# Aggregating before the feature product, and a redrawn prologue, in a two-layer graph kernel

## The chip, the cores and the metric

The kernel runs on one core of a Trainium2 chip. Time is device time in microseconds, as the median of several runs; one further execution was taken by the hardware profiler. The engines are called as the profile calls them: PE (matrix products; PEld its weight loads), DVE (VectorE), ACT (ScalarE), POOL (GpSimd) and SP (SyncE, whose queue here issues all transfers).

## The reference, cut to what matters

Sixteen graphs of 512 nodes and 128 features pass two layers, each followed by a residual and a layer norm.

```python
# layer 0
adj_hat = adj + eye(N);  d = sum(adj_hat, -1) ** -0.5
H = matmul(d[:, None] * adj_hat * d[None, :], x)
x1 = layernorm(x + relu(H @ W0.T + b0))
# layer 1: a 1x1 and a 17-tap convolution along the nodes, a message sum, a GRU cell
h = relu(bn1(conv1(x1)));  x_conv = relu(bn2(conv2(h)) + x1)
s = x1 @ w_se.T + b_se;    A = exp(-dist(s, s))      # reweighted messages
x_nmp = A @ relu(x1 @ w_msg.T + b_msg)
out = layernorm(x1 + gru([x_conv, x_nmp], x1))       # r, z, n gates
```

In the kernel A is multiplied by the adjacency: `em` (the exponentials) times `adjT`, called the mask below. The product with the 17 taps is done on four phases of the signal, in nine groups of taps named A1 to C3; B1, B3, B2, A2 and C2 are sums of the loaded taps.

## The kernel before

Graphs go in pairs: pair 0 is computed by a prologue and eight bodies follow, each of which finishes one pair and starts the next. Every engine has its own list of work, written out by hand; semaphores connect them. "Graph 0" and "graph 1" are the two of a pair. The text counts pairs and bodies from 0, so body 0 holds the first layer of pair 1.

The body's order on PE: the nine tap groups in five parts (`conv2`), between them the distance products (`distance`, L445) that feed `exps` on ACT (L717), which the mask on DVE follows (L974); then the features times W0 for the next pair (`first_layer_in`, L339), `gather` of graph 0 (L452), the adjacency products of both graphs (`first_layer_adj`, L350, 16 products of 128x128 each), `gather` of graph 1, then the gates of graph 0, between which the next pair's x1 is transposed (L372), put through `conv1` and through the message weights. In the trace a float32 product has two rows of records, so L350 stands as x32 for one graph. Products in halves (hi and lo, L331 to L333) have one record each.

First layer, as it is before: the product with W0 goes first, DVE scales it by `dinv` (`scale_in`, L861) into `yd`, PE multiplies by `adjT`, DVE adds `yd` (the identity's part, L870), scales and adds the bias, adds x, and takes the norm's statistics; POOL takes the power (L1256), DVE the shift (L856), ACT the norm (L595). Sums of rows of `adjN` on ACT (`degree`, L616) give `deg`, and POOL gives `dinv` from it. The loads of `adjT` for the next pair wait for this pair's mask, since they share the buffer; those of `adjN` for the row sums before them. `x1_lo` (L889) gives the low half of x1 that `conv1` waits for.

The prologue: graph 1's rows go into four idle tiles (`second_rows`); PE sums taps for B1, B3 and B2 (`tap_sum`, L360), POOL for C2 and A2 (L1277, L1278); ACT makes the high half of each group of taps (`weights_hi`, L621) and DVE the low half (`weights_lo`, L1194), and both make the signal's halves (`sig_h`, `sig_l`). `spare_products` keep PE busy where it would wait. At the end the last body has no next pair, and DVE, ACT and POOL work alone after the last gate.

Of the kernel before, what the change touches and what calls it, by code (L numbers as in the profile page):

```python
# [20 lines left out]
ALU = mybir.AluOpType  # L21
# [55 lines left out]
def gnn_kernel(nc, t, out):  # L77
    ctx = ExitStack()
    with ctx:
# [30 lines left out]
        xT = two("xT", [P, N])  # L110
# [48 lines left out]
        w2, w2_a2 = tap_tiles(early, 0, TAPS), tap_tiles(early, TAPS, GT)  # L159
# [7 lines left out]

        X1_BANK, MSG_BANK, Y1_BANK, ADJ_BANK, Y_BANK = (4, 5), (4, 5), (0, 2), (4, 5), (4, 5)
        SPARE_BANK = 1
        SUMMED = {"B2": (0, (0, 1, 2, 3)), "B1": (2, (0, 2)), "B3": (3, (1, 3))}  # L170
# [5 lines left out]
        def bank(i):  # L176
# [9 lines left out]
        adjN_in, adjN_half, adjN_second = sem("adjN_in"), sem("adjN_half"), sem("adjN_second")  # L186
# [4 lines left out]
        xN_in = [sem(f"xN_in{s}") for s in range(2)]  # L191
        out_stored = [sem(f"out_stored{s}") for s in range(2)]

        deg_ok, dinv_ok, y_mm, yd_ok, l0_mm, sum_ok, z_ok, y0_ok = (sem(x) for x in (
            "deg_ok dinv_ok y_mm yd_ok l0_mm sum_ok z_ok y0_ok").split())
# [23 lines left out]
        whole_taps = dict(B2=(summed("B2"), 1.0), B1=(summed("B1"), 1.0), B3=(summed("B3"), -1.0), A2=(w2_a2, 1.0),  # L219
# [9 lines left out]
        TAP_ORDER = ("A1", "A3", "B1", "B3", "B2", "C2", "A2", "C1", "C3")  # L229
# [26 lines left out]
        def _(sync):  # L256

            def load_features(pair, s, reuse):
                g = bass.ds(pair * 2 + s, 1)
                if reuse:  # L260
                    sync.wait_ge(y_mm, after(pair - 1, s))
                sync.dma_start(xT[s][:], t["xT"][g].rearrange("a p n -> p (a n)")).then_inc(xT_in[s], 16)
# [16 lines left out]

            def store(pair, s):  # L280
                sync.wait_ge(out_ok, after(pair, s))
                sync.dma_start(out[bass.ds(pair * 2 + s, 1)].rearrange("a (b p) d -> p (a b) d", p=P), outN[s][:]).then_inc(out_stored[s], 16)

            def body(pair, par, first=False, last=False):
                if not last:
                    load_degrees(pair + 1, 0, True)
                    for s in range(2):
                        load_features(pair + 1, s, True)
                        load_nodes(pair + 1, s, True)
                    load_degrees(pair + 1, 1, True)  # L290
                    load_edges(pair + 1, 0, True)
                    load_edges(pair + 1, 1, True)
                if not first:
                    store(pair - 1, 0)
                    store(pair - 1, 1)
# [5 lines left out]
            load_features(0, 0, False)  # L301
# [3 lines left out]
            for b in range(NB):  # L305
                sync.dma_start(second_rows[b][:, 0:N], second[:, b]).then_inc(adjN_second, 16)
            load_features(0, 1, False)
# [3 lines left out]
            load_edges(0, 1, False)  # L311
            load_nodes(0, 1, False)
            sync.wait_ge(adjN_second, 16 * NB)
# [14 lines left out]
        def _(pe):  # L328
# [6 lines left out]
            def first_layer_in(pair, s):  # L335

                pe.wait_ge(xT_in[s], loaded(pair))
# [1012 lines left out]
```

## Time and profile before

| | |
|---|---|
| median of 3 runs | 444.52 us (443.9 to 444.54) |
| the profiled execution | 442.81 us, its span 441.0 us |
| PE | 422.5 us busy, 96% of the span |
| DVE | 351.8 us, 80% |
| ACT | 258.6 us, 59% |
| POOL | 111.2 us, 25% |
| read from memory | 44.05 MB, 109 GB/s over the span |

The span is what the profile covers; 1.81 us of the profiled execution lie around it. Sums below are made against the span, and a difference is carried to the median as it stands.

### The profile page before, as it was taken

The numbers are of one execution on the slowest core, as the hardware profiler recorded it, in microseconds if no ns is written. First come the engines' busy times: TensorE is split into PE (matmuls) and PEld (weight loads), VectorE is DVE, ScalarE is ACT, GpSimd is POOL, SyncE is SP. The second block draws the span as 40 slices with busy tenths as digits, with TensorE's granted clock in tenths as the row PEclk, the third lists the DMA queues.
The fourth block names the chain that finished last, engine by engine and source line by source line (L and its number), as shares of the span: only waits on it lengthen the run. The fifth ranks groups of instructions, "written<-read, shape, count | busy, mean of one in ns | idle before, by whom it ended". The sixth has DMA issues, their size and how long they took to land.

```text
span 441.0 us, 7585 instructions
## 1 busy us (share of the span) xinstructions
PE 422.5 (96%) x2661; PEld 352.7 (80%) x2661; DVE 351.8 (80%) x907; ACT 258.6 (59%) x526; POOL 111.2 (25%) x113
## 2 busy tenths in 40 slices
PE   8998889999999999999999999999999999999992
PEld 6757767899878987899878988899878988789581
DVE  2477967898779977899878987799778988699745
ACT  3366753756556772757646672766737573765533
POOL 1240100414032240324122150323213150321213
PEclk9999999999999999999999999999999999999996
DMA  8960280206710094204810084203911071000101
GB/s 301 349 210 2 96 311 0 74 0 221 234 48 25 7 324 124 74 0 166 290 48 26 0 307 149 72 1 110 315 64 38 0 276 60 0 1 1 48 1 48
DMA packets 37350, 48.74 MB, mean 111 GB/s; under 512 B 1600, under 2 KB 18624, under 8 KB 37184
## 3 DMA queue, kind: packets, MB, share of 16 engines
q1 hardware_dynamic: 37312, 48.25, 31.8%
q8 instruction: 21, 0.34, 0.3%
q14 instruction: 17, 0.14, 0.1%
HBM read 44.05 MB, written 4.19 MB: 109 GB/s over the span
## 4 chain that ended last, share of the span: by engine, by line
PE 82%; DVE 5%; DMA 4%; ACT 3%; issue 2%; SPq 1%; POOL 1%; DVEq 0%; POOLq 0%; ACTq 0%
PE ps L331 16%; PE ps L332 15%; PE ps L333 15%; PE ps L350 12%; PE ps L452 10%; PE ps L392 3%; DMA adjT<-in_adjT 3%; PE ps L339 2%; PE ps L372 2%; PE ps L360 2%; PE ps L515 1%; PE ps L402 1%; PE ps L445 1%; ACT adjN L616 1%; DMA adjN<-in_adjN 1%
## 5 line engine op out<-in xcount | busy, mean ns | idle before, releaser
L331 PE MATMUL ps<-sig_h,w2h 128*128 128x256 f32 x320 | 92.8, 290 | 1.2 <-DVE sig_l L908 1.0
L332 PE MATMUL ps<-sig_l,w2h 128*128 128x256 f32 x320 | 90.8, 284 | 0.0
L333 PE MATMUL ps<-sig_h,w2l 128*128 128x256 f32 x320 | 90.7, 283 | 0.0
L1256 POOL TENSOR_TENSOR rstd<-rstd,neg_half 128x4 f32<-128x4 f32 x32 | 47.3, 1478 | 138.1 <-DVE rstd L851 134.4
L350 PEld LDWEIGHTS ps<-yd,adjT 128*128 128x128 f32 x512 | 58.4, 192 | 7.1 <-DVE yd L861 3.9
L331 PEld LDWEIGHTS ps<-sig_h,w2h 128*128 128x128 f32 x320 | 60.7, 190 | 3.9 <-issue 2.7
L595 ACT ACTIVATE xN<-xN,shift,rstd 128x128 f32<-128x128 f32 x64 | 26.4, 484 | 62.3 <-DVE shift L856 61.8
L350 PE MATMUL ps<-yd,adjT 128*128 128x128 f32 x512 | 58.8, 275 | 2.1 <-DVE yd L861 1.9
L332 PEld LDWEIGHTS ps<-sig_l,w2h 128*128 128x128 f32 x320 | 60.4, 189 | 0.3
L333 PEld LDWEIGHTS ps<-sig_h,w2l 128*128 128x128 f32 x320 | 60.5, 189 | 0.0
L452 PE MATMUL ps<-em,msg 128*128 128x512 f32 x128 | 57.4, 592 | 0.0
L616 ACT ACTIVATE adjN<-adjN 128x513 f32<-128x513 f32 x60 | 37.0, 621 | 20.1 <-DMA adjN<-in_adjN 20.1
L452 PEld LDWEIGHTS ps<-em,msg 128*128 128x128 f32 x128 | 23.2, 190 | 23.4 <-issue 23.4
L717 ACT ACTIVATE em<-ps 128x2048 f32<-128x2048 f32 x16 | 29.9, 1871 | 16.7 <-PE ps L445 16.7
L1283 POOL TENSOR_TENSOR gate_tiles<-gate_tiles,x1T 128x512 f32<-128x512 f32 x16 | 23.9, 1496 | 58.6 <-DVE gate_tiles L1037 53.4
L1256 POOL TENSOR_TENSOR dinv<-deg,neg_half 128x4 f32<-128x4 f32 x16 | 16.5, 1034 | 84.7 <-ACT adjN L616 84.7
L974 DVE TENSOR_TENSOR em<-em,adjT 128x2048 f32<-128x2048 f32 x16 | 36.6, 2289 | 1.2 <-ACT em L717 0.5
L595 ACT ACTIVATE mixed<-ps,shift,rstd 128x128 f32<-128x128 f32 x60 | 21.6, 457 | 5.5 <-DVE shift L856 5.5
L331 PE MATMUL ps<-x1h,whhh 128*128 128x512 f32 (+1 forms) x49 | 23.8, 485 | 0.4 <-DVE nml L1018 0.4
L1013 DVE SCALAR_TENSOR_TENSOR xcl<-gc,xch 128x512 fp32r<-128x512 f32 x16 | 16.5, 1065 | 8.9 <-ACT xch L724 8.9
L1018 DVE TENSOR_TENSOR nml<-ps,nmh 128x512 fp32r<-128x512 f32 x16 | 11.0, 686 | 15.8 <-ACT nmh L729 15.8
L1272 POOL TENSOR_TENSOR near<-hP 128x132 f32<-128x132 f32 x16 | 11.3, 707 | 35.5 <-ACT hP L640 35.5
(157 smaller groups left out, 927.6 us busy)
## 6 DMA issues: line engine op xcount, KB each, us to landing
adjT<-in_adjT SPq DMA_DIRECT2D x16, 1024.0 KB, 7.2
adjN<-in_adjN SPq DMA_DIRECT2D x14, 1024.0 KB, 5.7
xT<-in_xT SPq DMA_DIRECT2D x16, 256.0 KB, 5.6
xN<-in_xN SPq DMA_DIRECT2D x16, 256.0 KB, 2.6
out<-mixed SPq DMA_DIRECT2D x16, 256.0 KB, 2.4
em<-in_w2T SPq DMA_DIRECT2D x1, 1088.0 KB, 10.1
adjN<-in_adjN SPq DMA_DIRECT2D x2, 512.0 KB, 3.8
gate_tiles<-in_staged SPq DMA_DIRECT2D x1, 576.0 KB, 9.2
```

Of the source, the lines that this page charges most:

```text
L331: nc.tensor.matmul(o, wh, parts[0], start=start, stop=False)
L332: nc.tensor.matmul(o, wh, parts[1], start=False, stop=False)
L333: return nc.tensor.matmul(o, wl, parts[0], start=False, stop=stop)
L350: mm = nc.tensor.matmul(bank(ADJ_BANK[s])[:, nb * D:(nb + 1) * D], adjT[s][:, mb, nb * P:(nb + 1) * P], yd[s][:, mb, :], start=mb == 0 and ...
L452: mm = nc.tensor.matmul(bank(GATHER_BANK[s]), msg[:, s, b, 0:D], em[s][:, b, :], start=b == 0, stop=b == NB - 1)
L595: i = nc.scalar.activation(out_[:, b, :], src[:, b, :], ACT.Identity, bias=sh[:, b:b + 1], scale=rs[:, b:b + 1])
L616: i = nc.scalar.activation(adjN[:, b, :], adjN[:, b, :], ACT.Copy, accum_out=deg[s][:, b:b + 1])
L717: nc.scalar.activation(em[s].rearrange("p a b -> p (a b)"), ps[:, 4:8, :].rearrange("p a b -> p (a b)"), ACT.Exp, scale=2.0).then_inc(exp_ ...
L974: nc.vector.tensor_tensor(em[s], em[s], adjT[s][:], ALU.mult).then_inc(em_ok, 1)
L1013: nc.vector.scalar_tensor_tensor(natural(xcl[s][:]), gc[:, :, s, :].rearrange("p r i -> p i r"), 0.0, natural(xch[s][:].bitcast(FP32)), AL ...
L1256: nc.gpsimd.tensor_tensor(out_, src, neg_half[:, 0:out_.shape[1]], ALU.pow).then_inc(done, 1)
L1283: nc.gpsimd.tensor_tensor(kept[s], kept_factor[s], x1T[par][s], ALU.mult).then_inc(kept_ok, 1)
```

## The change

From pair 1 on the adjacency is applied first, to x scaled by `dinv`: `scale_in` reads `xN` instead of the product with W0, four products of 128x512 a graph take the place of sixteen of 128x128 and give the aggregate transposed, ACT copies it out (`aggT`, in the place of `xT`), and four products with W0 follow (`aggregate_through`). The added identity, which DVE used to add as `yd`, is now added by POOL to the four diagonal blocks of `adjT` (`add_self_loops`); after the products a transfer puts the loaded blocks back, before the mask reads them (`restore_edges`). `xT` is loaded for pair 0 only. In the body the degree pass goes ahead of `exps` of graph 0, `out_norm` goes behind the copies of the aggregate, the mask of graph 1 goes ahead of the second norm of graph 1, and the hidden part of the n gate goes ahead of x1's transposes. In the prologue graph 1's adjacency comes in four pieces with a semaphore each, B2 is summed by POOL, POOL makes graph 0's far signals and the mixed signals, the taps lie elsewhere in `em` (so that `exps` of graph 0 waits for the groups up to A2 only), and groups A3 and B3 move back.

```diff
-        w2, w2_a2 = tap_tiles(early, 0, TAPS), tap_tiles(early, TAPS, GT)
+        w2_a2, w2_b2 = tap_tiles(early, 0, GT), tap_tiles(early, GT, GT)
+        w2 = tap_tiles(early, NB * N // D - 1, TAPS)
...
-        TAP_ORDER = ("A1", "A3", "B1", "B3", "B2", "C2", "A2", "C1", "C3")
+        TAP_ORDER = ("A1", "B1", "B2", "B3", "C2", "A2", "A3", "C1", "C3")
...
+            def restore_edges(pair, s):
+
+                sync.wait_ge(l0_mm, after(pair, s))
+                edges = t["adjT"][bass.ds(pair * 2 + s, 1)]
+                sync.dma_start(self_loops[s], bass.AP(tensor=edges.tensor, offset=edges.offset, ap=[[N, P], [P * N + P, NB], [1, P]])).then_inc(restored[s], 16)
...
                     load_edges(pair + 1, 0, True)
                     load_edges(pair + 1, 1, True)
+                    restore_edges(pair + 1, 0)
                 if not first:
                     store(pair - 1, 0)
+                if not last:
+                    restore_edges(pair + 1, 1)
...
+            def aggregate(pair, s):
+
+                pe.wait_ge(loops_ok, after(pair - 1, s))
                 pe.wait_ge(yd_ok, after(pair, s))
...
+                for mb in range(NB):
+                    mm = nc.tensor.matmul(bank(ADJ_BANK[s]), yd[s][:, mb, :], adjT[s][:, mb, :], start=mb == 0, stop=mb == NB - 1)
                 mm.then_inc(l0_mm, 1)
+
+            def aggregate_through(pair, s):
+                pe.wait_ge(agg_ok, after(pair - 1, s))
+                for b in range(NB):
+                    mm = nc.tensor.matmul(bank(Y_BANK[s])[:, b * D:(b + 1) * D], aggT[s][:, b * P:(b + 1) * P], w0T, start=True, stop=True)
+                mm.then_inc(y_mm, 1)
...
+            def aggregate_out(pair, s):
+                act.wait_ge(l0_mm, after(pair, s))
+                nc.scalar.activation(aggT[s][:], bank(ADJ_BANK[s]), ACT.Copy).then_inc(agg_ok, 1)
...
                 if first:
-                    act.wait_ge(w_lo, CONV2_WEIGHTS)
+                    act.wait_ge(w_lo, (up_to("A2"), CONV2_WEIGHTS)[s])
...
+                else:
                     new_state(pair - 1, 1)
-                exps(pair, 0, first)
-                if not last:
-                    degree(pair + 1, 0)
+                    if not last:
+                        degree(pair + 1, 0)
+                    exps(pair, 0, False)
...
+                    dve.wait_ge(xN_in[s], loaded(pair))
+                    source = xN[s][:]
...
+            def add_self_loops(pair, s):
+
+                pool.wait_ge(adjT_in[s], (loaded(pair), loaded(pair - 1))[s])
+                nc.gpsimd.tensor_tensor(self_loops[s], self_loops[s], ident.unsqueeze(1).to_broadcast([P, NB, P]), ALU.add).then_inc(loops_ok, 1)
...
+                pool.wait_ge(far_taps, 2)
+                nc.gpsimd.tensor_tensor(w2_b2, w2_a2, w2_c2, ALU.add).then_inc(far_taps, 1)
```

The order on PE in body 0, from the end of the tap products (`em,msg` is `gather`; `yd,adjT` and `adjT,yd` the adjacency products; `first_weights,xN0` the transposes of x1). Before:

```order
L339 MATMUL ps<-first_weights,xT0 128x128 x4
L339 MATMUL ps<-first_weights,xT1 128x128 x4
L452 MATMUL ps<-em,msg 128x512 x4
L350 MATMUL ps<-yd0,adjT0 128x128 x16
L350 MATMUL ps<-yd1,adjT1 128x128 x16
L452 MATMUL ps<-em,msg 128x512 x4
...
L372 MATMUL ps<-first_weights,xN0 128x128 x4
```

And in the changed kernel:

```order
L479 MATMUL ps<-em,msg 128x512 x4
L373 MATMUL ps<-adjT0,yd0 128x512 x4
L373 MATMUL ps<-adjT1,yd1 128x512 x4
L379 MATMUL ps<-first_weights,xT0 128x128 x4
L479 MATMUL ps<-em,msg 128x512 x4
L379 MATMUL ps<-first_weights,xT1 128x128 x4
...
L399 MATMUL ps<-first_weights,xN0 128x128 x4
```

The products with W0 (x4, on xT) have moved from ahead of the first gather to behind the aggregates, one of them behind the second gather.

The order on DVE in body 0 (`em,adjT` is the mask, `w2l`, `wihl` and `whhl` the low halves of weights, `yd` the scaled input of the first layer). Before:

```order
L974 TENSOR_TENSOR em<-em,adjT0 128x2048
L984 SCALAR_TENSOR_TENSOR gate_tiles<-ps,bn_fac,gate_tiles 128x512
L974 TENSOR_TENSOR em<-em,adjT1 128x2048
L1005 SCALAR_TENSOR_TENSOR gc<-ps,bn_fac,gc 128x512
L1007 TENSOR_TENSOR gc<-gc,gate_tiles 128x512
L1194 SCALAR_TENSOR_TENSOR wihl<-gate_tiles,wihh 128x768
L1194 SCALAR_TENSOR_TENSOR whhl<-gate_tiles,whhh 128x384
L1005 SCALAR_TENSOR_TENSOR gc<-ps,bn_fac,gc 128x512
L1007 TENSOR_TENSOR gc<-gc,gate_tiles 128x512
L861 TENSOR_TENSOR yd0<-ps,dinv0 128x512
L861 TENSOR_TENSOR yd1<-ps,dinv1 128x512
```

And in the changed kernel:

```order
L1029 SCALAR_TENSOR_TENSOR gate_tiles<-ps,bn_fac,gate_tiles 128x512
L1244 SCALAR_TENSOR_TENSOR w2l<-em,w2h 128x512 x2
L1019 TENSOR_TENSOR em<-em,adjT0 128x2048
L1019 TENSOR_TENSOR em<-em,adjT1 128x2048
L905 TENSOR_TENSOR yd0<-xN0,dinv0 128x512
L1050 SCALAR_TENSOR_TENSOR gc<-ps,bn_fac,gc 128x512
L1052 TENSOR_TENSOR gc<-gc,gate_tiles 128x512
L1244 SCALAR_TENSOR_TENSOR wihl<-gate_tiles,wihh 128x768
L1244 SCALAR_TENSOR_TENSOR whhl<-gate_tiles,whhh 128x384
L1050 SCALAR_TENSOR_TENSOR gc<-ps,bn_fac,gc 128x512
L1052 TENSOR_TENSOR gc<-gc,gate_tiles 128x512
L905 TENSOR_TENSOR yd1<-xN1,dinv1 128x512
```

Two groups of tap halves (C1 and C3) now stand ahead of the masks, and `yd0` is made right behind them, without waiting for the gate weights and the last combination.

The order on ACT in the prologue, from x1 of pair 0 (`w2h`, `w1h` are high halves of weights, those from `ps` wait for PE's tap sums; `hP` is the output of conv1). Before:

```order
L621 ACTIVATE w2h<-em 128x128
L621 ACTIVATE w1h<-gate_tiles 128x128
L621 ACTIVATE w2h<-em 128x512 x2
L631 ACTIVATE x1T_0<-ps 128x512
L632 ACTIVATE x1h_0<-ps 128x512
L621 ACTIVATE w2h<-ps 128x512 x2
L595 ACTIVATE xN1<-xN1,shift1,rstd1 128x128 x4
L640 ACTIVATE hP0<-ps,bn_fac 128x4x128
L631 ACTIVATE x1T_0<-ps 128x512
L632 ACTIVATE x1h_0<-ps 128x512
L646 ACTIVATE sig_h<-hP0 128x132
L621 ACTIVATE w2h<-ps 128x512
```

And in the changed kernel:

```order
L666 ACTIVATE x1T_0<-ps 128x512
L667 ACTIVATE x1h_0<-ps 128x512
L652 ACTIVATE w2h<-em 128x128
L652 ACTIVATE w1h<-gate_tiles 128x128
L652 ACTIVATE w2h<-em 128x512
L626 ACTIVATE xN1<-xN1,shift1,rstd1 128x128 x4
L652 ACTIVATE w2h<-ps 128x512
L666 ACTIVATE x1T_0<-ps 128x512
L667 ACTIVATE x1h_0<-ps 128x512
L675 ACTIVATE hP0<-ps,bn_fac 128x4x128
L681 ACTIVATE sig_h<-hP0 128x132
L652 ACTIVATE w2h<-em 128x512
```

One group of taps instead of four stands ahead of x1's second norm, and the B2 group (the fourth `w2h` of the second list) is read from `em`, where POOL puts it.

## Rows read from the trace of the kernel before

**Rows 1.** Windows: body 4's stretch; us, PE busy (records), PE clock, DMA share, GB/s
```profile
264.91:315.27 50.36, 50.35 (x328) 1.00 0.35 116
```
**Rows 2.** Timeline of PE, first layer of body 4: start us, us, what it is
```profile
259.52 1.95 PE L339 MATMUL ps<-first_weights,xT 128*128 128x128 f32 x16
261.31 3.60 PE L452 MATMUL ps<-em,msg 128*128 128x512 f32 x8
264.75 7.31 PE L350 MATMUL ps<-yd,adjT 128*128 128x128 f32 x64
271.89 3.60 PE L452 MATMUL ps<-em,msg 128*128 128x512 f32 x8
```
**Rows 3.** Timeline of PE, conv1 of graph 1
```profile
285.92 0.40 PE L333 MATMUL ps<-nmh,wihl 128*128 128x512 f32 x1
286.33 0.47 PE L331 MATMUL ps<-x1h,w1h 128*128 128x512 f32 x1
```
**Rows 4.** Timeline of DVE: x1's low half in body 4, masks in body 5
```profile
285.54 0.69 DVE L889 TENSOR_TENSOR x1l<-x1T,x1h 128x512 fp32r<-128x512 f32 x1 [0.34 <-ACT x1h L632]
...
301.42 2.29 DVE L974 TENSOR_TENSOR em<-em,adjT 128x2048 f32<-128x2048 f32 x1
...
307.19 2.28 DVE L974 TENSOR_TENSOR em<-em,adjT 128x2048 f32<-128x2048 f32 x1
```
**Rows 5.** Timeline of ACT, body 5: exponentials of graphs 0 and 1
```profile
299.50 1.88 ACT L717 ACTIVATE em<-ps 128x2048 f32<-128x2048 f32 x1 [2.11 <-PE ps L445]
...
303.74 1.86 ACT L717 ACTIVATE em<-ps 128x2048 f32<-128x2048 f32 x1
```
**Rows 6.** Timeline of POOL: a 128x512 product and two powers
```profile
294.64 1.75 POOL L1283 TENSOR_TENSOR gate_tiles<-gate_tiles,x1T 128x512 f32<-128x512 f32 x1 [5.21 <-DVE gate_tiles L1037]
...
305.91 1.01 POOL L1256 TENSOR_TENSOR rstd<-rstd,neg_half 128x4 f32<-128x4 f32 x1 [0.99 <-DVE rstd L851]
307.36 2.98 POOL L1256 TENSOR_TENSOR rstd<-rstd,neg_half 128x4 f32<-128x4 f32 x1 [0.44 <-DVE rstd L851]
```
**Rows 7.** View of the tile adjT, its 16 loads
```profile
DMA to landing us min/median/max: 5.0/7.2/11.7
```
**Rows 8.** Timeline of PE, prologue and body 0
```profile
35.59 0.36 PE L331 MATMUL ps<-sig_h,w2h 128*128 128x256 f32 x1 [0.70 <-DVE sig_l L908]
...
48.43 0.51 PE L445 MATMUL ps<-nmh,dL 32*128 32x512 f32 x4 [1.73 <-ACT em L717]
49.28 0.36 PE L331 MATMUL ps<-sig_h,w2h 128*128 128x256 f32 x1 [0.34 <-DVE sig_l L908]
...
55.51 1.95 PE L339 MATMUL ps<-first_weights,xT 128*128 128x128 f32 x16
...
62.77 7.41 PE L350 MATMUL ps<-yd,adjT 128*128 128x128 f32 x64 [1.87 <-DVE yd L861]
...
73.05 0.79 PE L331 MATMUL ps<-x1h,whhh 128*128 128x512 f32 x1
```
**Rows 9.** Timeline of ACT, prologue and body 0
```profile
23.08 0.31 ACT L621 ACTIVATE w2h<-em 128x128 fp32r<-128x128 f32 x1 [0.90 <-DMA em<-in_w2T]
...
26.95 0.60 ACT L621 ACTIVATE w2h<-ps 128x512 fp32r<-128x512 f32 x1 [0.86 <-PE ps L360]
...
33.34 0.60 ACT L621 ACTIVATE w2h<-ps 128x512 fp32r<-128x512 f32 x1 [1.29 <-PE ps L360]
...
55.97 0.63 ACT L616 ACTIVATE adjN<-adjN 128x513 f32<-128x513 f32 x1 [2.42 <-DMA adjN<-in_adjN]
```
**Rows 10.** Timeline of POOL, prologue, a sum of taps
```profile
24.29 1.77 POOL L1278 TENSOR_TENSOR em<-em 128x512 f32<-128x512 f32 x1
```
**Rows 11.** Timeline of ACT, last body: both output norms, gather copy of graph 0
```profile
410.25 2.90 ACT L595 ACTIVATE mixed<-ps,shift,rstd 128x128 f32<-128x128 f32 x8 [3.25 <-DVE shift L856]
...
416.03 0.57 ACT L729 ACTIVATE nmh<-ps 128x512 fp32r<-128x512 f32 x1
```
**Rows 12.** Timeline of PE, last body, its first gate
```profile
417.95 0.47 PE L331 MATMUL ps<-x1h,whhh 128*128 128x512 f32 x1 [0.37 <-DVE nml L1018]
```

More of the change, by code:

```diff
@@ L256, in _, with load_first_features @@
         def _(sync):
[L258 to L262, printed above, removed]
+            def load_first_features(s):
+                sync.dma_start(xT[s][:], t["xT"][s:s + 1].rearrange("a p n -> p (a n)")).then_inc(xT_in[s], 16)
             def load_nodes(pair, s, reuse):
@@ L286, in body @@
                     load_degrees(pair + 1, 0, True)
-                    for s in range(2):
-                        load_features(pair + 1, s, True)
-                        load_nodes(pair + 1, s, True)
+                    load_nodes(pair + 1, 0, True)
+                    load_nodes(pair + 1, 1, True)
                     load_degrees(pair + 1, 1, True)
@@ L543, in body @@
                 gate(pair, par, 0, GATE_R, first)
+                gate_n_hidden(pair, par, 0, first)
                 if not last:
@@ L546, in body @@
                 gate(pair, par, 0, GATE_Z, first)
-                gates_n(pair, par, 0, first)
+                gate_n_input(pair, 0)
                 if not last:
@@ L561, in body @@
                 else:
-                    gates_n(pair, par, 1, first)
+                    gate_n_hidden(pair, par, 1, first)
+                    gate_n_input(pair, 1)
             pe.wait_ge(spare_ok, 1)
@@ L755, in body @@
                     mixed_hi(0, 0, True)
+                    exps(0, 0, True)
                     mixed_hi(0, 1, True)
-                if not first:
+                    degree(1, 0)
+                else:
                     new_state(pair - 1, 1)
-                exps(pair, 0, first)
-                if not last:
-                    degree(pair + 1, 0)
+                    if not last:
+                        degree(pair + 1, 0)
+                    exps(pair, 0, False)
                 exps(pair, 1, first)
@@ L766, in body @@
                     degree(pair + 1, 1)
-                if not first:
-                    out_norm(pair - 1, 0)
-                    out_norm(pair - 1, 1)
                 if first:
@@ L776, in body @@
                 if not last:
+                    aggregate_out(pair + 1, 0)
+                if not first:
+                    out_norm(pair - 1, 0)
+                if not last:
+                    aggregate_out(pair + 1, 1)
+                if not first:
+                    out_norm(pair - 1, 1)
+                gather_out(pair, 1)
+                if not last:
                     x1_norm(pair + 1, 0)
-                gather_out(pair, 1)
                 gate_r_out(pair, 0, first)
```

183 lines of the change are left out of this document (105 added, 78 removed).

## Prediction

> **What bounds the kernel now.** I first read the windows between the same point of successive bodies. A body takes 50.36 us and PE is busy for 50.35 of them at the full clock [rows 1]. So in the bodies only two things count: work taken from PE, and a wait that PE gets where it had none. Next the timeline of PE from the start to the first gate of body 0. There it does wait: 0.70 us before the tap products, 1.73 before the second distance product, 0.34 behind it, 1.87 before the first adjacency product [rows 8]. The reader should see that the prologue is not bound by PE's work but by a chain through ACT and DVE that PE follows. Last the end: PE waits 0.37 us before the last pair's first gate [rows 12], and then the gates are dense again. Three places then: six bodies alike, prologue with body 0, last body.
>
> **The bodies (1 to 6).** Removed on PE: 32 products of 128x128 for two graphs, from 264.75 to 271.89, 7.14 us. Added: eight of 128x512; four of that shape take 264.75 - 261.31 = 3.44 us, so 6.88 [rows 2]. The eight products with W0 (1.79 us, 261.31 - 259.52) stay as many, only later [rows 2]. Gain 0.26 us a body.
>
> DVE loses the addition of `yd`, ACT gains two copies of 128x512 (0.57 us each, as the gather copy, [rows 11]), POOL two additions of 128x512. The nearest POOL row of that size is 1.75 us [rows 6]; I take it, with 1.3 to 2.98 as bounds (2.98 is the longest POOL row). SP issues two transfers more and two less; the restoring ones stand ahead of the stores and of the next `adjN` load, which then starts some 8 us later than before, but its reader is half a body away. Nothing of this is on PE's path unless it comes late for one of these:
>
> - *Self loops of graph 1.* Body 5's gather begins at 259.52 + 50.36 = 309.9, so its aggregates would begin at 313.3 and 316.8. The mask of graph 1 began at 307.19 [rows 4]; now the norm of graph 1 (1.4, five short DVE instructions between the masks) stands behind it and it ends at about 308.3. The load of `adjT` is issued then and lands 5.0 us later at the least, 7.2 in the median of all sixteen [rows 7]. With 5.2: 313.5, plus POOL 1.75 = 315.3, 1.5 us early.
> - *Self loops of graph 0.* Loaded by about 309.5, but POOL first has graph 1's second power, which follows the moved norm: 309.7 to 310.8, addition to 312.6, 0.7 us early.
> - *The degree pass.* It goes between `new_state` and the exponentials of graph 0, which had 2.11 us of idle time before them; it took 303.74 - 299.50 - 1.88 = 2.4 us [rows 5]. So exponentials and mask of graph 0 come about 0.3 later, and those of graph 1 no later. PE reaches the second distance product after both.
> - *conv1 of graph 1.* Its input is ready at 285.54 + 0.69 = 286.23 and it starts at 286.33, 0.41 behind the last product [rows 3, 4]: already PE waits a little. The hidden part of the n gate, 0.7 us, is taken from ahead of conv1 of graph 0, where ACT used it to finish graph 1's norm. I book 0.1 us a body (0 to 0.3, where 0.3 is what three short ACT instructions behind each other could add).
>
> So 0.26 - 0.1 = 0.16 a body, six times: 1.0 us.
>
> **Prologue.** Until the taps land (23.08, ACT waited 0.90 for them, [rows 9]) nothing can be won on this path; the pieces of graph 1's adjacency, the earlier `yd` of graph 1 and the fourth spare product lie ahead of that. Behind it, ACT's chain up to graph 1's conv1 output loses A3 (0.60), B3 (0.60 and its wait of 0.86 for PE), and the B2 group's wait of 1.29 for PE's sums [rows 9]: 3.35 us if all counts. Against this stands POOL: the power for graph 1 is directly followed by the first of three tap sums (1.77 us each, [rows 10]), and DVE's shift and the first low halves, two SBUF inputs each, come just then. What such a meeting costs is seen where a power was issued 0.17 us into a mask: 2.98 us in place of 1.01 [rows 4, 6]. One sum in the way leaves 3.35 - 1.77 = 1.6. I take 2.0, near the lower end, because shift and sum are neighbours by the new order: the tap products start at 33.6 instead of 35.59. The Trainium skill, "SBUF — State Buffer", Who interferes with whom, says that a DVE instruction with two SBUF inputs and a GpSimd one that reads SBUF exclude each other for the whole instruction; the 2.98 us agree with it. By it the saving would be 1.6, without it 3.35.
>
> From there the tap products are dense in PE's time apart from the waits: 55.51 - 35.59 = 19.92. The 1.73 goes, since the exponentials now wait for fewer weights and stand ahead of the second mixed half; the 0.34 goes with it, since the mixed low halves follow. Tap products end at 33.6 + 19.92 - 2.07 = 51.4, and the first gather follows at once (W0's products are no longer there) and ends at 54.8.
>
> Then the loads set the pace. The mask of graph 0 stands behind two more groups of low halves (1.3); I put its end at 48.8 (48.4 to 49.4). Load 5.2 (5.0 to 7.2), POOL 1.75: the first aggregate starts at 55.8 (54.8 to 58). Graph 1's: mask 2.3 later, so 58.1 against the 59.2 at which PE wants it, hidden. The degree pass of graph 1 waited for its load until 55.97 [rows 9]; the load is issued five earlier, and the gate weights, the combination and `yd` of graph 1 are through at about 57.9, also hidden; if that cover went it would cost what it exceeds 59.2 by. Two aggregates, W0's products and one gather are 6.88 + 1.79 + 3.44 = 12.1 us, so the first gate starts at 67.9 instead of 73.05: 5.1 us won (3.0 to 7.0).
>
> **Last body.** Here the eight norms of the pair before (2.90 us, from 410.25) filled idle time of ACT. They now stand behind the gather copy, which ends at 416.6 [rows 11], and the first gate of graph 0 waits for four of them: 416.6 + 1.45, and 0.3 us more because DVE's combinations now follow graph 1's moved norm: 418.4 against 417.95 [rows 12]. Lost 0.45 (0 to 1.0).
>
> **Sum.** -1.0 - 5.1 + 0.45 = -5.6 us. The profiled span of 441.0 becomes 435.4, its execution 437.2; the median of the runs shown, 444.52, is 1.7 above that execution and I carry the difference to it: 438.9.
>
> **The rivals.**
>
> *A, more of the prologue is won (17%).* POOL's sums are in nobody's way: all 3.35, and the small gaps in PE's list that I left standing. The mask of graph 0 then ends 1.3 earlier. Gain 7 to 8, time 436.2 to 437.5. For it: the waits are real in the rows. Against it: the 2.98 us.
>
> *B, POOL is late in the prologue (20%).* It now makes B2's sum, graph 0's far and both mixed signals: eleven instructions in a row where it had six, and each can be caught by DVE, or catch it. If the exclusion that the power showed strikes twice, or the load takes its median of 7.2, 2 to 3 us of the 5.1 are lost: 441 to 442. The rule cited above works for this one.
>
> *C, slower (7%).* The aggregates wait in every body. Place: POOL's addition ahead of graph 1's aggregate. With a load of 7.2 and an addition of 2.98 it ends at 308.3 + 7.2 + 2.98 = 318.5 against 316.8, 1.7 us a body, and graph 0's addition delays it further. Six bodies of 1.7 are 10 us: 449. It decides from 0.93 us of wait a body on (5.6 / 6). For it: only POOL's additions are new on the way from load to product. Against it: 2.98 needs a mask beside it, and both masks are over by then; 7.2 needs another load in front, and the `adjN` load is now issued 4 us earlier and is out of the way.
>
> *D, nothing comes of it (6%).* The prologue's gain is eaten by loads and the bodies' by conv1: within 0.9 us of before. The loads would have to land at 61 instead of 54 for that.
>
> **How the numbers follow.** The forecast itself (437.5 to 440.5) holds 50%. The range of 8 in 10 takes in all of it, most of A and most of B: 436.3 to 441.6, with C, D and the tails of A and B outside. Within 0.2% (0.9 us) is about what a measurement of this kernel cannot tell from no change. Faster: forecast, A, B and a part of D, 0.89; same 0.05; slower 0.06.
>
> **What would show it.** In the trace after: the eight aggregate products take 6.88 us and bodies last 50.2; the aggregates of bodies 1 to 6 have no idle time before them; the first tap product stands near 33.6 and the second distance product has no wait; body 0's first aggregate waits about 1 us, for POOL; the first gate of body 0 stands near 67.9; in the last body the first gate waits for ACT. The prediction is wrong if bodies last 50.4 or more, if the first gate of body 0 stands behind 70, or if the tap sums on POOL hold up the B2 group.

## The result and the profile after

The changed kernel takes 441.2 us (median of 9 runs, 439.44 to 442.04) beside 443.67 for the kernel before (9 runs): ratio 0.9949, 95% interval 0.993 to 0.9968. By the ratio it is 2.3 us faster (the medians are 2.5 apart); 5.6 were forecast. Its profiled execution took 440.8 us with a span of 439.0, 2.0 less than before. First a window of the changed kernel over each of two bodies, from the second aggregate of body 0 on ([rows 1] of before):

```profile
core 0: us, PE busy (x) PEld busy (x) DVE busy (x) ACT busy (x) POOL busy (x), PEclk, DMA share, GB/s
64.77:114.90 50.13, 50.09 (x278) 38.74 (x279) 42.73 (x107) 28.59 (x58) 16.88 (x14) 1.00 0.33 105
114.90:165.03 50.13, 50.10 (x280) 38.70 (x279) 43.10 (x108) 32.49 (x68) 16.64 (x14) 1.00 0.35 117
```

PE is still busy all the time at the full clock, with a quarter of a microsecond less to do. From gate to gate (the first gate product of a body to that of the next) a body now lasts 50.03 to 50.08 us, where five of the six before lasted 50.29 to 50.36 and one 50.92. Body 5's first gather, its aggregates and the first products with W0 on PE, and POOL's work ahead of them, from the timeline ([rows 2, 6]):

```profile
308.27 3.60 PE L479 MATMUL ps<-em,msg 128*128 128x512 f32 x8
311.70 7.03 PE L373 MATMUL ps<-adjT,yd 128*128 128x512 f32 x16
318.57 1.05 PE L379 MATMUL ps<-first_weights,xT 128*128 128x128 f32 x8
```

```profile
304.54 2.99 POOL L1302 TENSOR_TENSOR rstd<-rstd,neg_half 128x4 f32<-128x4 f32 x1 [5.20 <-DVE rstd L890]
308.20 1.45 POOL L1302 TENSOR_TENSOR rstd<-rstd,neg_half 128x4 f32<-128x4 f32 x1 [0.67 <-DVE rstd L890]
309.62 1.27 POOL L1310 TENSOR_TENSOR adjT<-adjT,first_weights 128x512 f32<-128x512 f32 x1
...
312.15 1.27 POOL L1310 TENSOR_TENSOR adjT<-adjT,first_weights 128x512 f32<-128x512 f32 x1 [0.29 <-DMA adjT<-in_adjT]
```

The row of 16 holds the eight aggregate products, two records each, and shows no wait in brackets: both additions of the self loops are in time. Now the prologue on PE, the rows that answer to [rows 8]; the number in brackets is the idle time ahead of the row and what ended it:

```profile
28.73 0.55 PE L344 MATMUL ps<-x1h,w1h 128*128 128x512 f32 x1 [3.12 <-DVE w1l L1244]
...
29.92 1.95 PE L419 MATMUL ps<-columns,x1T 128*128 128x131 f32 x8
...
34.57 0.47 PE L344 MATMUL ps<-x1h,w1h 128*128 128x512 f32 x1 [1.09 <-DVE x1l L930]
35.34 1.05 PE L419 MATMUL ps<-columns,x1T 128*128 128x131 f32 x8
...
37.51 0.36 PE L344 MATMUL ps<-sig_h,w2h 128*128 128x256 f32 x1 [0.25 <-issue]
...
40.57 0.66 PE L429 MATMUL ps<-first_weights,rowsR 128*128 128x128 f32 x4 [1.04 <-DVE rowsR L1012]
...
55.93 3.60 PE L479 MATMUL ps<-em,msg 128*128 128x512 f32 x8
60.37 3.70 PE L373 MATMUL ps<-adjT,yd 128*128 128x512 f32 x8 [0.84 <-POOL adjT L1310]
64.77 3.70 PE L373 MATMUL ps<-adjT,yd 128*128 128x512 f32 x8 [0.70 <-POOL adjT L1310]
...
73.45 0.47 PE L344 MATMUL ps<-x1h,whhh 128*128 128x512 f32 x1
```

The first gate stands at 73.45, where it stood at 73.05 before. The two marks are not quite alike. Before, the gate follows a gather directly and its first record starts early and is long; now it follows the products with W0. So the second gate product is the better mark (before, then changed, at the start of the last body but one):

```profile
375.63 0.80 PE L331 MATMUL ps<-x1h,whhh 128*128 128x512 f32 x1
376.26 0.40 PE L332 MATMUL ps<-x1l,whhh 128*128 128x512 f32 x1
```

```profile
373.74 0.48 PE L344 MATMUL ps<-x1h,whhh 128*128 128x512 f32 x1
374.06 0.40 PE L345 MATMUL ps<-x1l,whhh 128*128 128x512 f32 x1
```

It comes 0.63 us behind the first before and 0.32 now. In body 0 it stands at 73.68 before and at 73.76 now. By either mark the redrawn prologue won nothing that shows at the gate. What was late is seen on DVE and POOL just before 28.73:

```profile
25.26 0.69 DVE L930 TENSOR_TENSOR x1l<-x1T,x1h 128x512 fp32r<-128x512 f32 x1
25.94 1.22 DVE L895 SCALAR_TENSOR_TENSOR shift<-mv,rstd 128x4 f32<-128x4 f32 x1
27.08 0.28 DVE L1244 SCALAR_TENSOR_TENSOR w2l<-em,w2h 128x128 fp32r<-128x128 f32 x1
27.28 1.35 DVE L1244 SCALAR_TENSOR_TENSOR w1l<-gate_tiles,w1h 128x128 fp32r<-128x128 f32 x1
```

```profile
25.87 1.26 POOL L1328 TENSOR_TENSOR gate_tiles<-em 128x512 f32<-128x512 f32 x1
27.09 1.39 POOL L1329 TENSOR_TENSOR em<-em 128x512 f32<-128x512 f32 x1
28.56 1.80 POOL L1331 TENSOR_TENSOR em<-em,gate_tiles 128x512 f32<-128x512 f32 x1
```

The shift on 4 columns was issued 0.07 us into the first sum and ended when that ended: it was shut out. `w1l` on 128 columns was issued 0.19 us into the second sum and ended 0.15 after it. Its like between the two, of the same size, took 0.28. Of the Trainium skill, "SBUF — State Buffer", Who interferes with whom, the rule that the two engines exclude each other for the whole instruction was cited in the prediction; these rows agree with it, and now DVE is the one that is shut out. And after the wait of 3.12 us PE runs at half its clock, 1.2 in place of 2.4 GHz. Windows of the changed kernel:

```profile
27.50:29.00 1.50, 0.27 (x1) 0.30 (x2) 1.50 (x2) 1.50 (x5) 1.42 (x2) 0.99 0.00 0
29.00:30.50 1.50, 1.50 (x6) 1.24 (x5) 0.23 (x1) 0.32 (x1) 1.36 (x1) 0.50 0.00 0
30.50:32.00 1.50, 1.50 (x9) 1.50 (x8) 0.09 (x1) 0.00 (x0) 0.00 (x0) 0.50 0.00 0
32.00:33.50 1.50, 1.49 (x6) 0.66 (x4) 1.28 (x3) 0.84 (x2) 0.00 (x0) 0.87 0.00 0
```

The four message products at 29.92 (eight records) took 1.95 us, those at 35.34 1.05. Last the first gate of the last body ([rows 12]) and ACT's norms ahead of it ([rows 11]):

```profile
416.11 0.50 PE L344 MATMUL ps<-x1h,whhh 128*128 128x512 f32 x1 [0.69 <-ACT mixed L626]
```

```profile
414.56 2.89 ACT L626 ACTIVATE mixed<-ps,shift,rstd 128x128 f32<-128x128 f32 x8
```

The span adds up from gate to gate. By the first gate product: prologue and body 0 +0.40; six bodies 300.29 us instead of 302.58, -2.29; last body 42.37 instead of 42.32, +0.05; what follows -0.16. By the second, which compares like with like: +0.08, -2.28, +0.39 (42.39 instead of 42.00) and -0.19. Together -2.00 either way.

### The profile page after: what moved, and what is told of

It reads as the page before. It is cut to its first block, busy times and chain, and to the rows that moved or that the text cites. A ratio compares the mean times of both kernels' runs of the same rounds, so it can differ in the third digit from the quotient of the medians.

```text
span 439.0 us, 6941 instructions
## 1 busy us (share of the span) xinstructions
PE 418.6 (95%) x2319; PEld 323.4 (74%) x2319; DVE 355.0 (81%) x887; ACT 265.8 (61%) x540; POOL 140.5 (32%) x134
## 3 DMA queue, kind: packets, MB, share of 16 engines
q1 hardware_dynamic: 42736, 48.25, 33.6%
## 4 chain that ended last, share of the span: by engine, by line
PE 82%; DVE 7%; DMA 3%; issue 2%; ACT 1%; POOL 1%; SPq 1%; DVEq 0%; POOLq 0%; ACTq 0%
PE ps L344 17%; PE ps L345 16%; PE ps L346 16%; PE ps L373 10%; PE ps L479 10%; PE ps L419 3%; PE ps L379 3%; DVE em L1019 2%; DMA xT<-in_xT 2%; PE ps L429 2%; DMA adjT<-in_adjT 2%; PE ps L399 2%; PE ps L544 1%; PE ps L472 1%; POOL rstd L1302 1%
## 5 line engine op out<-in xcount | busy, mean ns | idle before, releaser
L1302 POOL TENSOR_TENSOR rstd<-rstd,neg_half 128x4 f32<-128x4 f32 x32 | 49.7, 1554 | 150.0 <-DVE rstd L890 146.5
L373 PE MATMUL ps<-adjT,yd 128*128 128x512 f32 x112 | 49.6, 594 | 1.5 <-POOL adjT L1310 1.5
L759 ACT ACTIVATE xch<-gc 128x512 fp32r<-128x512 f32 x16 | 16.8, 1096 | 51.9 <-DVE gc L1052 51.9
L373 PEld LDWEIGHTS ps<-adjT,yd 128*128 128x128 f32 x112 | 21.2, 190 | 29.0 <-issue 25.5
L914 DVE SCALAR_TENSOR_TENSOR yd<-ps,dinv,b_rep 128x128 f32<-128x128 f32 x64 | 18.0, 344 | 14.9 <-PE ps L379 13.8
L344 PE MATMUL ps<-x1h,whhh 128*128 128x512 f32 (+1 forms) x49 | 21.6, 441 | 0.7 <-ACT mixed L626 0.7
L1310 POOL TENSOR_TENSOR adjT<-adjT,first_weights 128x512 f32<-128x512 f32 x14 | 18.9, 1353 | 8.8 <-DMA adjT<-in_adjT 8.7
```

What stands on the lines that cost most here:

```text
L344: nc.tensor.matmul(o, wh, parts[0], start=start, stop=False)
L373: mm = nc.tensor.matmul(bank(ADJ_BANK[s]), yd[s][:, mb, :], adjT[s][:, mb, :], start=mb == 0, stop=mb == NB - 1)
L1302: nc.gpsimd.tensor_tensor(out_, src, neg_half[:, 0:out_.shape[1]], ALU.pow).then_inc(done, 1)
L1310: nc.gpsimd.tensor_tensor(self_loops[s], self_loops[s], ident.unsqueeze(1).to_broadcast([P, NB, P]), ALU.add).then_inc(loops_ok, 1)
```

## The experiments

The kernel before was measured beside each: 442.74, 443.23, 442.96 and 442.89 us for e1 to e4, e5 to e8, e9 and e10, e11 and e12. Executions begin up to 2 us apart, since the first loads land at different times; so places in the prologue are counted from the first transposition of graph 0's `x1` (22.88 before, 23.23 after). The last column is the first gate product; for the row of before it stands 0.3 us too early beside the others, as told above (second gate product: 50.80 before, 50.53 after, 50.65 in e4). Positions are those of one profiled execution, medians those of all.

| kernel | median us | ratio, interval | tap products | gather 0 | first gate |
|---|---|---|---|---|---|
| before | | 1 | 12.71 | 34.42 | 50.17 |
| after | 441.2 | 0.9949, 0.993 to 0.9968 | 14.28 | 32.70 | 50.22 |
| e1 | 439.41 | 0.9918, 0.9897 to 0.9938 | 12.96 | 31.37 | 48.46 |
| e2 | 438.21 | 0.9896, 0.9872 to 0.992 | 11.49 | 30.00 | 49.63 |
| e3 | 437.87 | 0.9883, 0.9858 to 0.9908 | 11.18 | 29.60 | 46.65 |
| e4 | 440.51 | 0.9941, 0.992 to 0.9961 | 12.71 | 32.65 | 50.34 |
| e5 | 437.71 | 0.9869, 0.9844 to 0.9894 | 11.18 | 29.35 | 46.52 |
| e6 | 438.49 | 0.9887, 0.9861 to 0.9913 | 11.98 | 30.10 | 47.63 |
| e7 | 438.73 | 0.9889, 0.9863 to 0.9916 | 11.50 | 30.30 | 47.47 |
| e8 | 437.57 | 0.9854, 0.9828 to 0.988 | 11.27 | 30.30 | 46.72 |
| e9 | 438.56 | 0.9891, 0.9857 to 0.9926 | 11.17 | 29.70 | 47.99 |
| e10 | 439.34 | 0.9913, 0.9882 to 0.9944 | 11.68 | 30.22 | 49.51 |
| e11 | 441.74 | 0.9968, 0.9952 to 0.9984 | 11.19 | 29.72 | 51.16 |
| e12 | 440.9 | 0.9943, 0.9922 to 0.9964 | 11.42 | 29.57 | 51.37 |

**e1, spare products in the gap.** On the changed kernel; PE's program:

```diff
             tap_sum("B1")
+            spare_products(7)
             pe.wait_ge(w_hi, X1_WEIGHTS)
```

> Seven spare products are added behind PE's B1 sum, where PE of the changed kernel was idle for 3.12 us before conv1 of graph 0, after which its granted clock was 0.50. Theory 1 (the idle time lets the clock fall, and the fall costs on top of the idle): conv1 still starts at about 28.7, the granted clock stays 1.00, the tap products start at about 35.8 instead of 37.5, and the kernel gains 1.2 to 1.8 us. Theory 2 (PE only follows ACT and DVE there, so its clock costs nothing): tap products at 37.3 or later, gain under 0.3 us.

```profile
30.75 1.06 PE L419 MATMUL ps<-columns,x1T 128*128 128x131 f32 x8
```

The granted clock stayed at 1.00, conv1 of graph 0 began 5.70 us behind the transposition instead of 5.50, and the messages of graph 0 (the row above) took 1.06 us instead of 1.95. Tap products 1.3 and first gate 1.8 us earlier. So the half clock behind the wait was a cost of its own, though the wait itself was only filled.

**e2, the sums wait.** On the changed kernel; POOL's program:

```diff
                 pool.wait_ge(taps_in, 16)
+                pool.wait_ge(w_lo, X1_WEIGHTS)
```

> POOL's three tap sums wait until DVE has made the low halves that conv1 needs; the work stays. Theory 1 (DVE's shift and w1l, 1.22 and 1.35 us instead of 0.16 and 0.28, are shut out by the sums): shift 0.16, w1l 0.28, conv1 of graph 0 at about 26.5 instead of 28.7, no fall of the clock, tap products at 34 to 35, gain 2.5 to 3.5 us. Theory 2 (the new order itself, with the low halves behind shift and x1's low half, makes conv1 late): conv1 at 28 or later, gain under 0.5 us. Theory 3 (the B2 group, now summed later, takes the place): conv1 early, but tap products still at 37, with ACT waiting for POOL.

DVE's rows at the same place in this kernel:

```profile
26.08 0.16 DVE L895 SCALAR_TENSOR_TENSOR shift<-mv,rstd 128x4 f32<-128x4 f32 x1
26.16 0.28 DVE L1244 SCALAR_TENSOR_TENSOR w2l<-em,w2h 128x128 fp32r<-128x128 f32 x1
26.36 0.28 DVE L1244 SCALAR_TENSOR_TENSOR w1l<-gate_tiles,w1h 128x128 fp32r<-128x128 f32 x1
...
30.18 1.34 DVE L930 TENSOR_TENSOR x1l<-x1T,x1h 128x512 fp32r<-128x512 f32 x1 [0.19 <-ACT x1h L667]
```

2.1 us are back on DVE (1.22 + 1.35 - 0.16 - 0.28), conv1 of graph 0 begins 1.8 us earlier against the transposition (3.68 instead of 5.50), PE's wait ahead of it is 1.28 us and the clock does not fall behind it, and the tap products start 2.8 us earlier than in the changed kernel. The third sum now meets `x1l` of graph 1. In the profiled execution, the longest of the six (440.13 us, the others 437.64 to 438.88), most of it was lost again in body 0: PE waited 2.22 us for POOL ahead of the aggregates (the load had taken 6.3 us), and behind that wait the clock was granted at 0.60 and 0.50 in two windows of 1.5 us, so that the eight aggregate products (16 records) took 8.83 us instead of 7.03.

```profile
58.89 8.83 PE L373 MATMUL ps<-adjT,yd 128*128 128x512 f32 x16 [2.22 <-POOL adjT L1310]
```

**e3, both.** The wait of e2 and two spare products in place of seven.

> As the kernel whose sums wait, with two spare products behind PE's B1 sum. If the waiting sums alone keep the clock at 1.00, this gains nothing more (within 0.3 us). If PE's idle time before conv1 is still long enough to let the clock fall, it gains another 1 us or more.

The clock stays at 1.00, the first gate stands 3.6 us earlier than in the changed kernel, and the median 0.7% below it. Against e2 the two spare products gave 0.3 us at the tap products (11.18 instead of 11.49) and nothing in the median that can be told from zero (437.87, 438.21): the late sums alone keep the clock up ahead of conv1.

**e4, the bodies alone.** The kernel before with the new order of the bodies (aggregation first, self loops, new places of degree passes and norms), and its own prologue.

> The prologue of before with the bodies of the changed kernel (aggregation first from pair 1 on, their new orders). Theory 1 (the redrawn prologue gives nothing, all of the gain is from the bodies, 0.3 us each, six times): the first gate of body 0 at 71.5 to 73.0, time equal to the changed kernel's or up to 1.5 us less, 439.7 to 441.2 on its scale. Rival (the prologue does give a gain, and without it the bodies' later adjacency loads are exposed): 2 us or more slower than the changed kernel.

Ratio 0.9941 beside 0.9949 of the whole change: the redrawn prologue as a whole is worth nothing that these runs can tell, and what was won is the bodies.

**e5, rows ahead of far signals.** On e3, as are e6 and e7; POOL's program, and `far_hi(0, 0)` behind `rows_out` on ACT:

```diff
             def far_first():
                 pool.wait_ge(h_ok, 1)
+                pool.wait_ge(rows_ok, 3)
```

> On top of the kernel with the wait and two spare products (437.87 us, ratio 0.9883): GpSimd begins graph 0's far signals only when VectorE's distance rows are done, and ScalarE rounds them two groups later. Theory 1 (GpSimd's two-input work meets VectorE's row chain; its instructions on 24 and 48 columns took 0.62 to 0.75 us there where they take 0.19 in the kernel before, and TensorE waited 1.02 us for the last one): each row instruction is back at about 0.2 us, the wait ahead of the distance rows' transposes falls from 1.02 to 0.2 us at most, first gate of body 0 0.6 to 1.0 us earlier against the first layer, ratio 0.986 to 0.987. Rival (the rows are late for their own length, or GpSimd's late mixed signals take what is won): row instructions stay above 0.4 us, or a new wait of about 1 us appears ahead of the far or mixed products; ratio unchanged at 0.988.

DVE's row chain in e3, then in e5:

```profile
35.45 0.62 DVE L1002 CAST rowsR<-msg 128x48 fp32r<-128x48 f32 x1
36.10 0.22 DVE L1004 TENSOR_TENSOR rowsR<-msg,rowsR 128x48 f32<-128x48 f32 x1
36.36 0.75 DVE L1006 COPY rowsR<-rowsR 128x48 f32<-128x48 f32 x1
```

```profile
35.01 0.19 DVE L1002 CAST rowsR<-msg 128x48 fp32r<-128x48 f32 x1
35.24 0.22 DVE L1004 TENSOR_TENSOR rowsR<-msg,rowsR 128x48 f32<-128x48 f32 x1
35.49 0.19 DVE L1006 COPY rowsR<-rowsR 128x48 f32<-128x48 f32 x1
```

Both sides were right. The chain is at full speed and PE's 1.02 us of wait is gone, as theory 1 said. The two rows above that had been held, the CAST and the COPY, read one input each, so the condition of two SBUF inputs, under which the prediction booked such meetings, is too narrow for these rows. The rival's new wait, 1.14 us for the far low halves, came in its place. The first gate is 0.13 us earlier. In the same run POOL's power for the degrees, issued 1.2 us ahead of the two masks, took 6.53 us where the same one took 1.34 in e3.

**e6, third sum late.** On POOL, and conv1's output ahead of B2's halves on ACT and DVE:

```diff
                 pool.wait_ge(far_taps, 2)
+                pool.wait_ge(x1l_ok, 2)
```

> On top of the kernel with the wait and two spare products: the third tap sum (B2) on GpSimd waits until graph 1's low half of x1 is done, and ScalarE and VectorE take graph 1's conv1 output and messages ahead of B2's halves. Theory 1: the low half of x1 takes 0.68 us in place of 1.34, the wait ahead of graph 1's conv1 falls from 1.73 to about 1.1 us. But B2's halves come 0.6 us later, and TensorE needs them for its first tap product: between 0.5 us gained and nothing, ratio 0.987 to 0.989. Rival (the third sum is in nobody's way and x1 low is late through the transposes): wait stays at 1.5 to 1.7 us, and the kernel is slower by the later B2 group, ratio 0.990.

`x1l` took 0.69 us instead of 1.34 and PE's wait fell from 1.73 to 1.09; the tap products then waited 1.52 us for B2's high half, and the first gate came 1.0 us later than in e3. Shown for the meeting, no gain for the kernel.

**e7, mask ahead.** In body 0 on DVE, the combination of the far products behind graph 0's mask, and `yd` of graph 1 ahead of the second mixed combination:

```diff
-                    combine_far(0, True)
                     weights_lo(up_to("A3"), CONV2_WEIGHTS)
                 mask(pair, 0)
-                if not first:
-                    combine_far(pair, False)
+                combine_far(pair, first)
```

> On top of the kernel with the wait and two spare products: in body 0 VectorE's combination of the far products stands behind the mask of graph 0, and yd of graph 1 ahead of the second mixed combination. Theory 1 (the loads of adjT, issued behind the masks, and GpSimd's additions behind them set the first aggregate; 0.50 us of wait for GpSimd, 0.61 for yd): mask of graph 0 ends 0.7 us earlier, the load is issued that much earlier, the waits ahead of the two aggregates go from 0.50 and 0.61 to below 0.1 and below 0.3, first gate 0.5 to 1.0 us earlier, ratio 0.986 to 0.987. Rival (what sets the landing is the DMA queue, not the issue, since the same load took 5.0 to 7.2 us): the addition starts at the same time, nothing won, ratio 0.988.

The mask came 0.7 us earlier against the first transposition (load issued at 49.30, and 50.96 in e3, which began 0.95 later), but the addition began at 56.79 instead of 56.09, and PE waited 1.46 us. The rival held: the earlier issue brought no earlier landing. The load of `adjN` stood 1.7 us ahead of this one (issued at 47.61); in e3 it stood 2.7 us ahead, and `adjT` took 5.1 us.

**e8, the three together,** with the last body's norms back ahead of the convolution's halves (e3 + e5 + e7 + that).

> The wait, the two spare products, the rows ahead of the far signals, the mask ahead of the combination, and in the last body the eight norms back in their old place ahead of the convolution's halves. Sum if the parts add: 0.8 + 0.8 us in the prologue, and in the last body the wait ahead of the first gate (0.69 us for ScalarE in the kernel after) goes back to about 0.4: 1.9 us below 437.9, so 436.0, ratio 0.984. If the later mixed signals and the earlier mask compete for VectorE, only the larger one counts: 436.8, ratio 0.986.

437.57 us, ratio 0.9854: this version beats the kernel before by 1.5% and the changed one by about 1% (0.9854 / 0.9949). From e3 it cannot be told apart, and neither of the two sums that were expected, 436.0 and 436.8, was reached: the parts do not add. The last body took 42.27 us instead of 42.37; its first gate waited 0.61 us, now for DVE's `nml`.

**e9, far signals on DVE.** On e8; `far_first` leaves POOL, and on DVE:

```diff
+            far_signals(0, 0)
             far_signals(0, 1)
```

> On top of the kernel with all three (437.57 us, ratio 0.9854): graph 0's far signals are made by VectorE between its near low halves and graph 1's far signals, as in the kernel before; GpSimd keeps both mixed signals. Theory 1 (GpSimd's late far signals cost TensorE 1.17 us ahead of the far products): that wait goes to 0.2 us at most, the wait of 0.61 us ahead of the last mixed products goes too, the first gather starts 1.2 to 1.8 us earlier against the first tap product; then the adjacency loads set the first aggregate again, so 0.4 to 1.0 us stay: ratio 0.983 to 0.9845. Rival (VectorE is full there, so the far products wait for it all the same, now for low halves of A3): the wait stays above 0.8 us, ratio 0.985 to 0.986.

The wait of 1.17 us is gone and PE reached the gather 0.6 us earlier. But POOL's first mixed signal, across seven DVE instructions, took 3.85 us (0.89 for the next), a new wait of 0.72 came ahead of the mixed products, the one of 0.6 behind them stayed, and PE waited 1.90 us for the self loops. The first gate came 1.3 us later than in e8 and the median is 1.0 higher, with intervals that just overlap; a miss.

**e10, loads apart.** On e9; SP's program, body 0:

```diff
                     sync.wait_ge(em_ok, after(pair - 1, s))
+                    if pair == 1 and s == 1:
+                        sync.wait_ge(adjT_in[0], 32)
```

> On top of the kernel with the far signals on VectorE: in body 0 SyncE issues graph 1's adjacency load only when graph 0's has landed. Theory 2 (the three loads of 1 MB share some 400 GB/s, so an earlier issue of graph 1's load takes from graph 0's; that is why a mask 1 us earlier brought no earlier landing): graph 0's load lands 4.6 to 5.2 us after its issue instead of 5.5 to 7.3, the first aggregate has at most 0.3 us of wait, graph 1's load lands 5 us after that and GpSimd's addition is just in time or up to 0.8 us late: first gate 0 to 0.8 us earlier. Rival (a load has its own pace, whatever is beside it): graph 0's lands no earlier, graph 1's 2 us later, the second aggregate waits 1 to 2 us and the kernel is 1 to 2 us slower.

Theory 2 fell. Graph 0's `adjT`, issued at 49.33, landed at 56.96, 7.6 us later, with no other `adjT` load under way. Graph 1's, with nothing ahead, was issued at 56.98, landed 5.4 us later and was late for the second aggregate by 1.35 us.

**e11, edges first.** On e9; SP's program, body 0: `load_edges(1, 0)` ahead of `load_degrees(1, 1)`.

> On top of the kernel with the far signals on VectorE (438.56 us): in body 0 SyncE issues graph 0's adjT load ahead of graph 1's adjN load. In nine runs so far graph 0's adjT landed 7.8 to 9.3 us after adjN's issue, however long after it it was issued itself (0.6 to 3.5 us), and 5.0 us after its issue where nothing was ahead. Theory 3 (adjN's load ahead of it sets its landing, not its own issue): it lands 5.0 to 5.4 us after its issue instead of 7.5, the wait of 1.90 us ahead of the first aggregate goes to 0.3 at most; adjN then lands 2 us later than now, and yd of graph 1 may be up to 1.5 us late for the second aggregate. First gate 0.4 to 1.6 us earlier against the first tap product, ratio 0.986 to 0.988. Rival (the masks and low halves that run beside the load slow it, or the issue queue does): landing stays at 7 us or more after the issue, the first aggregate waits as before and the second longer, ratio 0.990 to 0.992.

SP's issues, and POOL's and ACT's first instruction behind each load:

```profile
50.72 0.37 SPq L280 DMA_DIRECT2D adjT<-in_adjT  x1
51.13 0.51 SPq L275 DMA_DIRECT2D adjN<-in_adjN  x1
```

```profile
56.31 1.27 POOL L1316 TENSOR_TENSOR adjT<-adjT,first_weights 128x512 f32<-128x512 f32 x1 [4.74 <-DMA adjT<-in_adjT]
```

```profile
59.01 0.63 ACT L651 ACTIVATE adjN<-adjN 128x513 f32<-128x513 f32 x1 [7.21 <-DMA adjN<-in_adjN]
```

Theory 3 holds for the load: `adjT` now lands 5.6 us after its issue (5.4 for the one with nothing ahead in e10, where the expectation has 5.0), and `adjN`, second in the row, 7.9. The time was foretold wrongly: the second load carries a longer chain (degree pass of 2.5 us, power, the gate weights' low halves, `yd`), and PE waited 4.07 us instead of 1.90. Behind that wait the clock was at 0.62, 0.50 and 0.74, and the four products of the second aggregate (eight records) took 5.37 us instead of 3.70. This execution, 443.1 us, was one of the two longest of twelve; the median, 441.74, is still 3.2 above e9's.

**e12, mixed signals ahead.** On e11; ACT's program, body 0: `mixed_hi(0, 1)` ahead of `exps(0, 0)`.

> On top of that: ScalarE rounds graph 1's mixed signals ahead of graph 0's exponentials. The waits of 0.72 us (mixed low halves) and 0.60 us (far combination behind the mask) come from that round half, which stood behind 1.86 us of exponentials, while the mask that needs these waited for VectorE's low halves all the same. Theory (order on ScalarE): both waits go to 0.2 us at most, the mask of graph 0 starts 0.8 to 1.0 us earlier, and with it the load of adjT: first gate 0.8 to 1.3 us earlier than in the kernel with the loads alone, ratio 0.984 to 0.986. Rival (GpSimd's mixed signals, 3.85 us of one instruction where another took 0.89, hold the same point): the wait ahead of the mixed products only changes its name and stays above 0.5 us; gain below 0.4 us.

The two waits are gone and the mask starts 1.1 us earlier (11.39 against 12.46 behind the first tap product), but the second distance product now waits 1.16 us for the exponentials, and of the gain nothing reaches the gate: PE waited 3.20 us for `yd` and then ran at half the clock for some six microseconds.

```profile
59.60:62.80 3.20, 0.09 (x1) 0.00 (x0) 3.16 (x4) 0.42 (x2) 2.12 (x2) 0.87 0.32 82
62.80:64.30 1.50, 1.42 (x2) 0.84 (x3) 1.29 (x2) 0.14 (x1) 0.00 (x0) 0.50 0.00 1
64.30:65.80 1.50, 1.50 (x3) 0.56 (x2) 0.52 (x1) 1.50 (x2) 0.00 (x0) 0.50 0.00 0
...
67.30:68.80 1.50, 1.50 (x3) 0.66 (x2) 0.62 (x2) 0.00 (x0) 0.00 (x0) 0.51 0.00 0
68.80:70.30 1.50, 1.50 (x11) 1.17 (x10) 0.00 (x0) 0.60 (x1) 0.00 (x0) 1.00 0.00 0
```

## Why the prediction was wrong

**The bodies.** Right in kind and too small: 1.0 us was forecast for six, 2.29 were measured. Five of the six are 0.29 us shorter on the median (50.34 to 50.05): the 0.26 of PE's work came, as [rows 2] had it, and the 0.1 booked against it for graph 1's conv1 did not. The other 0.6 us is one body of 50.92 us in the profile before, in which PE was idle for 0.45; such a body was in none of the traces after, so I count it as chance, not as the change's. Loads, additions (1.27 us, at the lower bound; 1.75 was taken) and the degree pass were all in time; rival C did not occur.

**The tap products' start: the step that failed.** The prediction took 33.6, 2.0 us of 3.35 saved, and priced the meeting of POOL's sums with DVE as one sum of 1.77 us in the way. They started at 37.51; 0.35 of the 3.9 us between is the later start of this execution. Two things stood in its place. Two sums, not one, each shut out a short DVE instruction, one behind the other on the same chain (2.1 us on DVE, 1.8 at conv1 of graph 0, e2). And behind the wait that this gave PE its clock was at half (e1, without that: tap products 1.3 us earlier). With both put right (e3), the tap products start 1.5 us earlier than before, still not 2.0. There the third sum meets `x1l` of graph 1 and costs 0.65 us; put off in turn, it makes B2's halves late (1.52 us, e6). The full 3.35 was never within reach in these runs: PE's path to conv1 of graph 1 goes through its transposition and `x1l`, and PE waited 1.09 us there in the changed kernel although `x1l` took its undisturbed 0.69. Before, PE had summed taps in that time.

**Tap products to gather.** 17.8 us were forecast, 18.42 measured. The waits of 1.73 and 0.34 went, as said, and a new one of 1.04 came for the distance rows, which I had not priced: POOL's far and mixed signals held three DVE instructions on 24 and 48 columns, 0.61 to 0.74 us each where 0.19 was usual, and in e5, without that, the wait is gone.

**The loads.** The first aggregate's wait was foretold at about 1.0 and was 0.84. The second was called hidden and waited 0.70, for POOL's addition behind the second load; so gather to gate took 17.52 us instead of the 16.5 of the forecast. The landing was taken as 5.2 us from the issue; in the changed kernel it was 5.45, with the `adjN` load 2.7 us ahead. But e7 and e10 show 7.5 and 7.6 us behind an `adjN` load of 1 MB issued 1.7 us before it, e11 5.6 with `adjN` behind, and e10 5.4 for a load with nothing ahead. Had the mask been as early as forecast, this might have eaten part of the gain; no run has it that early.

**The last body.** +0.45 was foretold, and it came: the gate waits for ACT, 0.69 us, 0.3 more than before, and from the second gate product to the same of the last body it is +0.39. That the first gate product shows only +0.05 comes from its early record before. Undone in e8 it gave 0.1.

**The rivals.** B named the mechanism ("strikes twice") and gave 2 to 3 us; 5.2 to 5.5 were missing at the first gate (5.1 foretold, 0.1 to 0.4 lost), and the clock's fall was in none of the rivals. So it is in part luck that 441.2 lies within B's times and within the range: the bodies gave 1.3 us more than forecast, 0.6 of it chance, and the kernel before, measured again beside the change, stands at 443.67 instead of 444.52. In D the landing that would undo the gain is about 59 by the prediction's own terms (54 + 5.1), not 61. Why the prologue as redrawn comes out at just the old time (e4) is chance of the sizes, not a common limit: e3 and e8 move it by 3.6 and 3.5 us.

What stays open: how the price splits between the shut-outs that e8 still has, and how much of the difference between e3, e5, e7 and e8 in the medians is more than the measurement's uncertainty. The sums at another place altogether were not tried.

## What to carry to other kernels

Ahead of moving work to GpSimd, list what VectorE does there in the same microseconds and book for every short instruction in the chain that reads SBUF the whole length of the GpSimd instruction that it can meet, one-input casts and copies included (0.19 became 0.62 and 0.75 in e3): a shift of 0.16 became 1.22, once per meeting, not once per change. After every new wait of TensorE read the granted clock behind it as well; in these traces waits of 1.87 (before), 1.90 (e9) and 1.97 us (e10) were followed by the full clock, those of 2.22, 3.12, 3.20 and 4.07 by 3 to 6 us at or near half of it. That is what these executions show, and no limit was measured. And before a load is issued earlier, see what it queues behind.

## What the hardware showed

- The exclusion between DVE and POOL works both ways, and one instruction can be held by several others in turn: POOL's power on 4 columns took 1.0 us alone and 6.53 across the last low halves and two masks (e5); a mixed signal of 396 columns took 0.89 and, across seven DVE instructions, 3.85 (e9).
- Filling 3 us of PE's wait with products nobody reads (e1) kept the clock at 1.00 and brought the tap products 1.3 us forward, with no instruction of the path changed.
- Two loads of 1 MB issued 0.4 us apart (e11) landed 5.6 and 7.9 us after their issue; from 53 to 59 us the queue moved 347 to 402 GB/s.
